# alpha @ hw as three fp32r products, with the work around it in a new order

### Which function is being tuned?

```python
h = maximum(layernorm(x), 0)                 # x: (64, 128, 512), adj: (64, 128, 128)
alpha = einsum('bno,bmo->bnm', h @ wq, h @ wk)
alpha = softmax(maximum(alpha, 0) * (adj != 0), axis=1)
x = x + einsum('bnm,bmo->bno', alpha, h @ weight)
h = maximum(layernorm(x), 0)
q, k, v = heads(h @ Wq + bq), heads(h @ Wk + bk), heads(h @ Wv + bv)
p = softmax(where(adj == 0, -inf, q @ k.T * 32 ** -0.5))
x = x + merge(p @ v) @ Wo + bo
```

### What does the change do?

alpha and hw are each stored as a high and a low fp32r part: ScalarE writes the high parts (`exp_alpha`, `scale_hw`), VectorE the low ones (`alpha_lo`, `lo_hw`), and `alpha_hw` is three fp32r products in place of one fp32 product. `project_v` of graph 0 is cut in two, with `alpha_hw` of graph 1 between the halves. VectorE's order around the residual is new: in the steady step `lo_hw` twice, both residuals, the statistics, `mask_scores` 7, `norm_apply`, `row_max` 7. GpSimd's `centre` also waits for `lo_hw` of the pair before, and `add_bo` has a wait in one more step. The first and the last step have an order of their own, and the split of wk is cut in two in the prologue. The core of the diff:

```diff
@@ -329,12 +338,14 @@
                 pool.tensor_tensor(rstd[:, which], var_eps[:, which], minus_half[:],
                                    ALU.pow).then_inc(ln_rstd[which], 1)
-            def add_bo(n, parity, ahead):
+            def add_bo(n, parity, prev, ahead):
                 wait(pool, xn1_ready, n, 2, 2)
                 if ahead:
                     wait(pool, hT0_split, n, 1, 2)
+                elif prev:
+                    wait(pool, probs_ready, n, UNITS, 0)
                 pool.tensor_tensor(xs[:, parity], xs[:, parity],
                                    bo[:].rearrange("p (a d) -> p a d", a=1).to_broadcast([P, PAIR, D]),
                                    ALU.add).then_inc(bo_added, 1)
...
@@ -342,6 +353,8 @@
             def centre(n):
                 wait(pool, xT_in, n, 16, -16)
                 wait(pool, row_in, n, 16, -16)
+                wait(pool, hw_split, n, 2, -1)
                 pool.tensor_tensor(xT_sb[:].rearrange("p c b n -> p c (b n)"),
                                    xT_sb[:].rearrange("p c b n -> p c (b n)"),
                                    norm_row[:, 0:1].rearrange("p w b n -> p w (b n)").to_broadcast([P, C, PAIR * P]),
...
@@ -363,7 +376,7 @@
                 if prev and more:
                     inverse_root(g + 1, 1)
                 if more:
-                    add_bo(g + 1, 1 - parity, prev and more2)
+                    add_bo(g + 1, 1 - parity, prev, more2)
             over_pairs(pool, step)
...
@@ -413,11 +426,13 @@
                                                 bias=alpha_nmax[:, b:b + 1],
                                                 accum_out=alpha_sum[:, b:b + 1])
                 last.then_inc(alpha_exp, 1)
+                wait(act, alpha_exp, n, 1, 1)
+                nc.scalar.activation(alphaT_hi[:], alphaT[:], ACT.Copy).then_inc(alpha_hi_ready, 1)
             def scale_hw(n, b):
                 wait(act, alpha_ready, n, 1, 1)
                 wait(act, hw_done, n, 2, b + 1)
-                nc.scalar.activation(hw[:, b], banks[:, hw_bank[b]], ACT.Copy,
+                nc.scalar.activation(hw_hi[:, b], banks[:, hw_bank[b]], ACT.Copy,
                                      scale=alpha_rsum[:, b:b + 1]).then_inc(hw_ready, 1)
             def relu_h1(n):
...
@@ -498,28 +514,37 @@
                 exp_scores(g, 3)
                 if more:
                     exp_alpha(n)
+                if not prev:
+                    scale_hw(n, 0)
+                    scale_hw(n, 1)
                 copy_probsT(g, 1)
                 if not prev:
-                    scale_hw(n, 0)
+                    copy_probsT(g, 2)
                 exp_scores(g, 4)
                 if prev and more:
                     scale_hw(n, 0)
-                if more:
+                if prev:
+                    copy_probsT(g, 2)
+                if prev and more:
                     scale_hw(n, 1)
-                copy_probsT(g, 2)
                 copy_probsT(g, 3)
+                if not more:
+                    copy_v(g, 1, 0)
                 exp_scores(g, 5)
-                copy_v(g, 0)
+                if more:
+                    copy_v(g, 0, 0)
                 exp_scores(g, 6)
-                copy_v(g, 1)
-                if more:
+                if more:
+                    copy_v(g, 1, 1)
                     relu_h1(n)
                 exp_scores(g, 7)
+                if not more:
+                    copy_v(g, 0, 1)
                 copy_probsT(g, 4)
+                copy_probsT(g, 5)
+                copy_probsT(g, 6)
                 if not more:
                     att_hi(g, 0)
-                copy_probsT(g, 5)
-                copy_probsT(g, 6)
                 if more:
                     place_qk(n, 0)
                 if more2:
...
@@ -617,6 +641,18 @@
                 wait(dve, alpha_exp, n, 1, 1)
                 nc.vector.reciprocal(alpha_rsum[:], alpha_sum[:]).then_inc(alpha_ready, 1)
+            def alpha_lo(n):
+                wait(dve, alpha_hi_ready, n, 1, 1)
+                nc.vector.tensor_tensor(alphaT_lo[:], alphaT[:], alphaT_hi[:].bitcast(F32),
+                                        ALU.subtract).then_inc(alpha_split, 1)
+            def lo_hw(n, b):
+                wait(dve, alpha_ready, n, 1, 1)
+                wait(dve, hw_ready, n, 2, b + 1)
+                nc.vector.scalar_tensor_tensor(hw_lo[:, b], banks[:, hw_bank[b]], alpha_rsum[:, b:b + 1],
+                                               hw_hi[:, b].bitcast(F32), ALU.mult,
+                                               ALU.subtract).then_inc(hw_split, 1)
             def residual0(n, parity, b):
                 wait(dve, ao_done, n, 2, b + 1)
...
@@ -734,40 +788,53 @@
                 mask_scores(g, parity, 3)
                 row_max(g, 2)
                 normalise(g, 0)
+                if not prev:
+                    mask_alpha(n)
                 row_max(g, 3)
                 normalise(g, 1)
                 if not prev:
-                    norm0_stats(n + 1, parity)
+                    normalise(g, 2)
+                    normalise(g, 3)
                 if prev:
                     residual1(g - 1, 1 - parity, 0, o_bank)
-                if more:
+                if prev and more:
                     mask_alpha(n)
                 mask_scores(g, parity, 4)
-                normalise(g, 2)
-                row_max(g, 4)
-                normalise(g, 3)
+                if prev:
+                    normalise(g, 2)
                 if not prev:
                     alpha_sums(n)
+                    alpha_lo(n)
+                    lo_hw(n, 0)
+                row_max(g, 4)
+                if prev:
+                    normalise(g, 3)
                 mask_scores(g, parity, 5)
+                if not prev:
+                    lo_hw(n, 1)
                 if prev and more:
                     alpha_sums(n)
-                if prev:
+                    alpha_lo(n)
                     residual1(g - 1, 1 - parity, 1, o_bank)
                 row_max(g, 5)
                 mask_scores(g, parity, 6)
                 normalise(g, 4)
                 row_max(g, 6)
+                if prev and more:
+                    lo_hw(n, 0)
+                    lo_hw(n, 1)
                 if more:
                     residual0(n, 1 - parity, 0)
-                mask_scores(g, parity, 7)
-                if more:
                     residual0(n, 1 - parity, 1)
                     graph_stats(1, n, xs[:, 1 - parity], 0)
                     graph_stats(1, n, xs[:, 1 - parity], 1)
                     mean_var_eps(1, n)
+                mask_scores(g, parity, 7)
+                if more:
+                    norm_apply(1, n, xs[:, 1 - parity], xn1)
                 row_max(g, 7)
-                if more:
-                    norm_apply(1, n, xs[:, 1 - parity], xn1)
+                if not more:
+                    residual1(g - 1, 1 - parity, 1, o_bank)
                 normalise(g, 5)
                 normalise(g, 6)
                 if more:
...
@@ -869,8 +936,11 @@
             def alpha_hw(n, b):
-                wait(pe, hw_ready, n, 2, b + 1)
-                nc.tensor.matmul(banks[:, hw_bank[b]], alphaT[:, b], hw[:, b], start=True,
+                wait(pe, alpha_split, n, 1, 1)
+                wait(pe, hw_split, n, 2, b + 1)
+                nc.tensor.matmul(banks[:, hw_bank[b]], alphaT_hi[:, b], hw_hi[:, b], start=True, stop=False)
+                nc.tensor.matmul(banks[:, hw_bank[b]], alphaT_hi[:, b], hw_lo[:, b], start=False, stop=False)
+                nc.tensor.matmul(banks[:, hw_bank[b]], alphaT_lo[:, b], hw_hi[:, b], start=False,
                                  stop=True).then_inc(ao_done, 1)
             def transpose_x1(n):
...
@@ -907,7 +979,9 @@
                 else:
                     wait(pe, y_ready, g, 2, -1)
-                by_rows(banks[:, v_bank[b]], hT1_hi, hT1_lo, b, v_hi, v_lo).then_inc(v_done, 1)
+                last = by_rows(banks[:, v_bank[b]], hT1_hi, hT1_lo, b, v_hi, v_lo, first, end)
+                if end == C:
+                    last.then_inc(v_done, 1)
             def scores(g, half, more):
                 wait(pe, qk_ready, g, 4, 2 * half + 2)
...
@@ -1057,32 +1131,40 @@
                     project_hw(n, 0)
                 transpose_probs(g, 0, more)
                 scores(g, 1, more)
-                transpose_probs(g, 1, more)
-                if prev:
-                    project_o(g - 1, 1, more)
-                if prev and more:
-                    project_hw(n, 0)
                 if not prev:
                     project_hw(n, 1)
+                transpose_probs(g, 1, more)
+                if prev and more:
+                    project_o(g - 1, 1, more)
+                    project_hw(n, 0)
+                if not more:
+                    project_v(g, 1, more)
                 transpose_probs(g, 2, more)
                 if prev and more:
                     project_hw(n, 1)
```

(101 more changed lines are left out.)

### What does the profiler show before the change?

The page is one execution under the profiler, slowest core; times in us unless marked ns, Lnnn a source line. Parts: engine busy times, 40 slices in busy tenths (PEclk is TensorE's granted clock), DMA queues, the critical chain, the costliest instruction groups (busy, mean ns, idle before and its releaser), DMA issues.

```text
span 1512.2 us, 35167 instructions
## 1 busy us (share of the span) xinstructions
PE 1502.1 (99%) x12980; PEld 1320.7 (87%) x12980; DVE 996.7 (66%) x2127; ACT 904.7 (60%) x3117; POOL 194.2 (13%) x133
## 2 busy tenths in 40 slices
PE   9999999999999999999999999999999999999998
PEld 5898888998888988889988889888899888898887
DVE  5775676665676656766656766657666567665565
ACT  4565565565665655655655656556556556565566
POOL 0011111011101011110111010111101111101100
PEclk9999999999999999999999999999999999999999
DMA  6111121111111111111112110111111211112000
GB/s 219 60 49 51 49 56 42 42 35 49 56 42 49 34 49 49 56 42 42 35 49 56 42 49 28 55 49 56 42 42 35 49 56 42 51 34 47 22 15 29
DMA packets 65349, 73.50 MB, mean 49 GB/s; under 512 B 21168, under 2 KB 37552, under 8 KB 65328
## 3 DMA queue, kind: packets, MB, share of 16 engines
q1 hardware_dynamic: 63600, 72.95, 16.8%
q10 hardware_dynamic: 1728, 0.27, 0.1%
HBM read 56.37 MB, written 16.84 MB: 48 GB/s over the span
## 4 chain that ended last, share of the span: by engine, by line
PE 96%; DVE 2%; ACT 1%; DMA 1%; issue 0%; POOL 0%; SPq 0%; DVEq 0%
PE banks L809 12%; PE banks L810 12%; PE banks L811 12%; PE banks L798 12%; PE banks L797 11%; PE banks L799 11%; PE banks L952 7%; PE banks L924 5%; PE banks L963 4%; PE banks L858 4%; PE banks L873 3%; PE banks L821 2%; PE banks L1009 1%; DVE probs L653 0%; DMA probs<-in_L_gnn_Wo 0%; DVE probs L641 0%
## 5 line engine op out<-in xcount | busy, mean ns | idle before, releaser
L444 ACT ACTIVATE probs<-probs,nmax 128x128 f32<-128x128 f32 x1024 | 398.2, 398 | 61.2 <-DVE nmax L646 60.6
L641 DVE SCALAR_TENSOR_TENSOR probs<-banks,mask_add 128x512 f32<-128x512 f32 x256 | 169.9, 684 | 169.9 <-PE banks L963 163.9
L444 ACT ACTIVATION_READ_ACCUMULATOR probs<-probs,nmax 128x1 f32 x1024 | 201.2, 196 | 0.0
L653 DVE TENSOR_TENSOR probs<-probs,rsums 128x512 f32<-128x512 f32 x256 | 180.0, 703 | 8.7
L646 DVE TENSOR_REDUCE nmax<-probs 128x4 f32<-128x512 f32 x256 | 171.2, 679 | 0.1
L451 ACT ACTIVATE probs<-banks 128x512 f32<-128x512 f32 x256 | 144.2, 592 | 20.5 <-PE banks L952 18.6
L809 PE MATMUL banks<-hT_hi,wq_hi 128*128 128x256 f32 x512 | 149.7, 292 | 0.1
L809 PE MATMUL banks<-hT_hi,m_hi 128*128 128x256 f32 x512 | 146.9, 287 | 0.8 <-DVE hT_lo L602 0.6
L952 PE MATMUL banks<-ident,probs 128*128 128x128 f32 x1024 | 145.4, 274 | 0.9 <-DVE probs L653 0.9
L811 PE MATMUL banks<-hT_hi,wk_lo 128*128 128x256 f32 x512 | 143.5, 280 | 0.0
L810 PE MATMUL banks<-hT_lo,wq_hi 128*128 128x256 f32 x512 | 143.5, 280 | 0.0
(11 more groups left out here) (102 smaller groups left out, 3651.0 us busy)
## 6 DMA issues: line engine op xcount, KB each, us to landing
x_in_sb<-in_x SPq DMA_DIRECT2D x32, 512.0 KB, 3.5
out_x<-xs SPq DMA_DIRECT2D x31, 512.0 KB, 3.8
xT_sb<-in_xT SPq DMA_DIRECT2D x30, 512.0 KB, 3.3
norm_row<-norm_rows SPq DMA_DIRECT2D x30, 256.0 KB, 4.8
adj_sb<-in_adj SPq DMA_DIRECT2D x32, 128.0 KB, 2.2
adjT_sb<-in_adjT SPq DMA_DIRECT2D x32, 128.0 KB, 2.3
probs<-in_L_gnn_wq SPq DMA_DIRECT2D x4, 256.0 KB, 6.3
probs<-in_L_gnn_wk SPq DMA_DIRECT2D x4, 256.0 KB, 6.8
```

The costliest lines, as they stand in the source:

```text
L444: last = nc.scalar.activation(probs[:, u, j], probs[:, u, j], ACT.Exp, bias=nmax[:, u, j:j + 1], accum_out=sums[:, u, j:j + 1])
L641: nc.vector.scalar_tensor_tensor(probs[:, u], banks[:, 0:HC, i * P:(i + 1) * P], SCALE, mask_b, ALU.mult, ALU.add).then_inc(score_masked, 1)
L653: nc.vector.tensor_tensor(probs[:, u], probs[:, u], rsums[:, u].rearrange("p (h a) -> p h a", a=1).to_broadcast([P, HC, P]), ALU.mult).the ...
```

### What were the times without the change?

| what | value |
|---|---|
| time, median of 3 (lowest to highest) | 1515.23 us (1514.78 to 1515.32) |
| the profiled execution's own time | 1514.26 us |
| its span in the profile | 1512.2 us |
| granted TensorE clock, mean | 1.000 |
| TensorE (PE) busy | 1502.1 us, 99% |
| VectorE (DVE) busy | 996.7 us, 66% |
| ScalarE (ACT) busy | 904.7 us, 60% |
| GpSimd (POOL) busy | 194.2 us, 13% |
| TensorE's share of the chain that ended last | 96% |

### What did the forecast say?

The prediction took TensorE, busy 99% of the span, to bound the kernel. From 1515.2 us it added 17 for the steady pairs (saving less new wait) and took off 2 for the end: 1530 us, range 1503 to 1538.

### What happened to the run time?

Run time went up by 1.3%.

| what | before | after |
|---|---|---|
| time, median (lowest to highest) | 1515.01 us (1514.29 to 1515.32) | 1534.62 us (1534.09 to 1536.02) |
| the profiled execution's own time | 1514.26 us | 1536.02 us |
| its span in the profile | 1512.2 us | 1533.9 us |
| TensorE busy | 1502.1 us | 1507.5 us |
| VectorE busy | 996.7 us | 1043.4 us |

The changed kernel is slower: ratio 1.0131, 95% interval 1.0118 to 1.0143, medians 19.6 us apart.

A forecast was written before the change was run, and what follows sets the result against it.

The forecast's parts named there:

- A pair saves 0.32 us.: Both alpha @ hw of a pair: six fp32r products of 0.234 us replace two of 0.86 us; about 10 us in 31 pairs.
- VectorE's path takes 6.5 to 6.6 us, against 5.8: Second residual to normalisation 6 on VectorE, against TensorE's work from the second alpha @ hw's end to the third transpose.
- transposes 5 and 6 wait about 0.8 us: On TensorE behind the second alpha @ hw: the transposes of probabilities 5 and 6 wait about 0.8 us together for VectorE.
- The wait behind them, ahead of q: The split of h1 right behind the transposes, ahead of the first product of q, may add 0.1 us.
- 15 to 18 us for 30 steps: Steady pairs: a balance of +0.5 to +0.6 us each, over 30 pairs 15 to 18 us.
- The end gives back 2 us.: Last steps: the gated GpSimd addition and the last step's new order give back an estimated 2 us.
- the mechanism that the forecast put first: Last step but one: GpSimd's addition, now gated; a normalisation beside it takes 2.90 us, elsewhere 0.69.
- The sign: Whole kernel: slower by over 0.2%, chance 0.68; within 0.2%, chance 0.05.
- a faster kernel: VectorE's path 0.8 us shorter than summed, nothing waits, 0.32 us per pair stays: 1504 us; faster by over 0.2%, chance 0.27.

### Why was the prediction right?

**The main cause, as forecast.** The kernel got slower, 1515.0 to 1534.6 us, because the change made VectorE's path longer than the work that TensorE has left to do meanwhile. The path runs from the end of the second alpha @ hw (second residual, statistics, norm_apply) to the end of normalisation 6, that is of unit 6 of the 8 units of attention probabilities, which TensorE transposes next. TensorE, which had hardly a gap before, now waits in every steady step. The path takes 6.52 us from the start of the second residual to the end of normalisation 6, and TensorE would reach the transpose that needs it 5.8 us after the second alpha @ hw ends. With 0.17 us for the hand-offs between the engines at both ends of the path, transposes 5 and 6 together start 0.88 us late. Two experiments show it from either side: with mask_scores 7, row_max 7 and norm_apply alone put back in their old order (path 5.98 us) the kernel took 1517.8 us, and with three products of v in place of six ahead of the second alpha @ hw (TensorE has 0.7 us more to do behind it) it took 1516.6 us.

**"A pair saves 0.32 us."** Right in size: the product takes 0.70 us from its first start to the next instruction, against 0.86 for the fp32 one. The page "FP8 and Floating Point Precision" of the Trainium skill, under "TensorE Precision Notes", says that true FP32 makes four passes through the array. The rows agree roughly: 0.86 us is 3.7 times the 0.233 us of one fp32r product of the same shape, so three of those come out only a fifth cheaper.

**"VectorE's path takes 6.5 to 6.6 us, against 5.8; transposes 5 and 6 wait about 0.8 us."** Measured 6.52, and 0.88. The wait behind them, ahead of q, is 0.05 us: the first product of q starts 0.53 us after transpose 6, before 0.48. With the saving, -0.32 + 0.88 + 0.05 = +0.61 us per pair. The step grew from 46.19 us on average to 46.83 us, and 29 such differences are 18.5 us; two longer steps add 1.9 us. The forecast was 15 to 18 us for 30 steps, a little low.

**"The end gives back 2 us."** Right in size, 1.9 us behind the start of the last step but one, but only in part by the mechanism that the forecast put first. Before, GpSimd's addition lay beside normalisation 5 of that step, which took 2.90 us, and the transposes behind it started 1.04 us late together. Now the gated addition starts at 1491.96 and the normalisation takes 0.69 us, but the transposes are still 0.80 us late, for VectorE's longer path. From the step's `alpha_product`, the 16 matmuls by which the steps are told apart, to its first product of q it takes 23.36 us (1467.11 to 1490.47), before 23.88 us (1443.53 to 1467.41): 0.5 us less, of which 0.32 us is the cheaper product. The other 1.4 us are gained behind that point, where the last step has its new order; no run isolates them.

**What the forecast left out: the first step.** It took the start to be unchanged, and 3.1 us were lost up to step 1: 2.5 us in the first step, and 0.6 us ahead of it, in the prologue, which the change also altered and which no run isolates. The changed order has the statistics of pair 2 made in the prologue and no longer in the first step, so that in this step `norm_row`, an input of GpSimd's subtraction `centre`, is read from 65.57 us on and not from 76.65. `centre` then runs right behind the inverse root, together with norm_apply, which takes 3.0 us for 1.0; TensorE waits 2.8 us for it. With `centre` alone moved ahead of the inverse root the kernel took 1531.7 us, 2.9 us less; norm_apply took 1.0 us, TensorE's wait was 0.8 us, and the first step was 2.7 us shorter. The page "SBUF — State Buffer" of the Trainium skill, under "Who interferes with whom", states that VectorE and GpSimd share one pair of ports, which a `tensor_scalar` may hold in its two-port mode, while a reduction, or an instruction with at most one SBUF input outside such a mode, isn't disturbed. This case agrees: 3.0 against 1.0 us for norm_apply, and beside the same subtraction 0.68 us for a reduction, and 0.68 and 0.74 us for `mask_scores` and `lo_hw`, which each read one large operand from PSUM and one from SBUF, as long as without it.

**Whether the added work on VectorE was the cause.** No. The low parts (three more instructions per pair, 1.9 us of records) are made in the experiments too, and the time came back. They fill time in which VectorE stood idle (before, it waited 3.42 us ahead of the first residual). What they do cost is a limit on how early the second alpha @ hw can start: with the old order and three products ahead, it starts 0.1 to 0.2 us late for the low part of hw, and the kernel took 1511.3 us, 0.15 us per pair faster than before and not the 0.32.

**How much of it was right.** The sign, the path and the size of its wait came out as forecast. The range, 1503 to 1538 us, was wide enough to hold a faster kernel too, and the point of 1530 us is 4.6 us low: the first step and one longer step in the middle were not in the sum.

**What stays open.** One of the steady steps near the middle takes longer in each of the changed kernels, by 0.8 to 1.8 us; in the changed kernel itself VectorE waits once for something that the profile puts to no engine:

```profile
679.53 0.69 DVE L706 TENSOR_TENSOR xs<-xs,banks 128x512 f32<-128x512 f32 x1 [2.83 <-remote]
```

The kernel before has one such wait too, shorter, and at it no step gets longer (46.21 us):

```profile
1221.08 0.69 DVE L670 TENSOR_TENSOR xs<-xs,banks 128x512 f32<-128x512 f32 x1 [1.22 <-remote]
```

No run isolates this wait; in the changed kernel the longer step is 1.8 of the 20.5 us.

### What carries over to other kernels?

Where one engine has no gaps, price an order by two lengths: from the event that both sides share to the instruction that joins them, once along the helper's path and once along the busy engine's own work. Moving work from behind such an event to ahead of it shortens the busy engine's side, and an instruction that leaves a gap which waited anyway lengthens the helper's; here 1.4 us and 0.6 us turned a slack of about 1.1 us (7.2 us of TensorE's work, less a path of 5.92 us and 0.17 us of hand-offs) into a wait of 0.9 us. And whoever makes an input arrive earlier moves the work that uses it too: look what it will then run beside.

### What did the runs show of the hardware that was not expected?

norm_apply, two `tensor_scalar` from SBUF to SBUF, took 3.00 us beside a GpSimd subtraction of 128x1024 that took 2.34 us, and 1.00 us without it. A three-product fp32r chain behind a group of fp32 transposes, or behind a wait, has its second product 0.31 us after its first, where 0.23 us is usual. The first record is longer there by the same 0.08 us (0.47 or 0.48 for 0.39 us), so the modelled ends of the two are 0.23 to 0.24 us apart as always. What a wait costs shows in the end of the first product; the longer step between the starts adds nothing to it.
